# A two-hop graph network layer: ScalarE takes 16 rows of one more chunk from GpSimd's gather

## The chip, the cores and the metric

The kernel runs on one core of one Trainium2 chip. The metric is the device time of one execution in microseconds (us). Three executions of the kernel before took 5265.39, 5289.35 and 5291.42 us; their median is 5289.35 us. The profile is of another execution, which took 5276.54 us.

## The reference

A graph has 12,500 nodes with 64 features each and 212,500 edges with a type (64 types). Two hops are computed; after each, the features are normalised row by row and mixed into `res`, and a layer norm ends the work. The heart of it:

```python
def _hop(emb, head, tail, rel_e, W, N):
    a_input = jnp.concatenate([emb[head], emb[tail]], axis=-1)
    e = jnp.sum(a_input @ W * rel_e, axis=-1)
    e = jax.nn.leaky_relu(e, NEG_SLOPE)
    seg_max = jax.ops.segment_max(e, head, num_segments=N)
    ex = jnp.exp(e - seg_max[head])
    denom = jax.ops.segment_sum(ex, head, num_segments=N)
    alpha = ex / denom[head]
    agg = jax.ops.segment_sum(emb[tail] * alpha[:, None], head, num_segments=N)
    return agg + emb
```

So each edge needs one row of 64 floats (256 bytes) of its tail node, fetched by an index that only the data gives.

## The kernel before, in words

**The setup stage** (to about 811 us) sorts the edges by head on the chip, on VectorE with help of TensorE and ScalarE. Its end makes small tables. At L531 VectorE writes `spans`, which holds for each of 56 groups the byte offsets of the 128 tail rows of the group's last chunk. SyncE then writes tables to DRAM, in this order on one queue: `marks_d` (L261), `tails_d` from `spans` (L262: 128 partitions by 56 values of 4 bytes, transposed, so each value is a write of its own), `links` (L264) and `first_ix` (L265). After that SyncE waits until all have landed (the semaphore metaw), and a barrier over all engines ends the stage. GpSimd meanwhile makes 24 early gathers for hop 0 (L119).

**The main stage** of a hop goes over 55 groups (NGRP) of 32 chunks (CG) of 128 edges. In step g the engines work on two groups: on the logits of group g and on the sums of group g-1.

- GpSimd fetches tail rows with one indirect DMA per chunk (L796): 128 rows of 256 bytes into `G`. From group 2 on it skips chunk 31. It may fetch for group g once ScalarE has scaled those chunks of group g-2 (`sc_ok`).
- The 128 rows of chunk 31 are fetched by plain DMAs of one row each, whose address comes from a register (`row_loads`, L732). SyncE issues rows 0 to 79, ScalarE rows 80 to 127. Each engine first fetches a list of offsets from `tails_d` (L737, L869), one group ahead.
- TensorE makes `psX` from one-hot edge types and a window of a product table (L811 to L814), and `psY`, the weighted rows summed by head (L860).
- VectorE makes one-hot heads (L928) and types (L911) for eight chunks at a time, waits for the eight gathers, multiplies `psX` by the one-hots and rows to get a logit column (L944), does the segment maximum over small tiles (L951 to L968), and adds `psY` to `acc` (L985), from chunk 16 of a step on.
- ScalarE has in a step the following order: the 48 row loads for group g (L732), the next list (L869), the exponential `arow` (L886, after VectorE's `dec` at chunk 6), `wS` and `aS` (L890, L891, after TensorE's L855), and 32 scalings of fetched rows (L899), which both TensorE's L860 and later gathers wait for.

VectorE waits for groups of eight gathers by the semaphores `gath`; at chunk 31 it waits for SyncE's and ScalarE's row loads of that group.

After 55 groups the hop's closing stage normalises the rows; at the end of hop 0 it also builds the new product table and GpSimd makes 36 early gathers for hop 1. Then the main stage runs again, and the last closing stage writes the output.

Of the kernel before, what the change touches and what calls it, by code (L numbers as in the profile page):

```python
# [6 lines left out]
def gnn_kernel(nc, x, src, dst, etype, rel, W, out):  # L7
# [3 lines left out]
    L = 128  # L11
    N, D = x.shape
# [22 lines left out]
    CG = 32  # L35
# [7 lines left out]
    firsts = nc.dram_tensor("firsts", [COLS], f32, kind="Internal").ap()  # L43
    lasts = nc.dram_tensor("lasts", [COLS + 1], f32, kind="Internal").ap()
    links_d = nc.dram_tensor("links", [NGRP + 1, 2, CG], f32, kind="Internal").ap()
    tails_d = nc.dram_tensor("tails_d", [(COLS // CG) * L], i32, kind="Internal").ap()
    first_ix = nc.dram_tensor("first_ix", [NGRP + 1, CG], i32, kind="Internal").ap()

    ctx = ExitStack()
    with ctx:  # L50
# [72 lines left out]
        with ExitStack() as s0:  # L123
# [21 lines left out]
            hraw, traw, yraw = (raw[:, k * COLS:(k + 1) * COLS] for k in range(3))  # L145
            ixt = sb(s0, "ixt", [L, 2 * CG], i32)
            firstb = sb(s0, "firstb", [L, CHUNKS])
            spans = sb(s0, "spans", [L, COLS // CG], i32)
            eT = sb(s0, "eT", [D, 4 * L])
            w1 = sb(s0, "w1", [D, 3, D])  # L150
            wT = sb(s0, "wT", [D, 4, D])
# [78 lines left out]
            @block.sync  # L230
            def _(sp):
                sp.wait_ge(fill, 5)

                for raw_t, given, there in ((hraw, src, heads_in), (traw, dst, edges), (yraw, etype, edges)):
                    rows = given.rearrange("(p c) -> p c", c=RC)
                    for p0, p1 in ((0, 112), (112, RP)):
                        sp.dma_start(raw_t[p0:p1, 0:RC], rows[p0:p1, :]).then_inc(there, 16)
                sp.dma_start(w1[:, 0, :], W[D:2 * D, :]).then_inc(wloads, 16)
                sp.dma_start(w1[:, 1, :], W[0:D, :]).then_inc(wloads, 16)
                sp.dma_start(w1[0:T, 2, :], rel).then_inc(wloads, 16)  # L240
                halves = ((0, NB // 2), (NB // 2, NB))
                for b0, b1 in ((0, NB // 2), (NB // 2, NB - 1)):
                    sp.dma_start(rows_of(b0, b1), x[b0 * L:b1 * L, :].rearrange("(b p) d -> p b d", p=L)).then_inc(xloads, 16)
                sp.dma_start(rows_of(NB - 1, NB)[0:N - (NB - 1) * L, 0, :], x[(NB - 1) * L:N, :]).then_inc(xloads, 16)
                sp.wait_ge(xloads, 48)
                for b0, b1 in halves:
                    sp.dma_start(tab[0].rearrange("(b p) d -> p b d", p=L)[:, b0:b1, :], rows_of(b0, b1)).then_inc(zrow, 16)
                sp.wait_ge(zrow, 32)
                sp.wait_ge(typ_ok, 1)
                sp.dma_start(types_lin.rearrange("(b p e) -> p b e", p=L, e=L), typb[:, :, :]).then_inc(metaw, 16)  # L250
                sp.wait_ge(ends_ok, 1)
                sp.dma_start(firsts.rearrange("(a c) -> a c", a=1), headO[0:1, :]).then_inc(ends_out, 16)
                sp.dma_start(lasts[1:COLS + 1].rearrange("(a c) -> a c", a=1), headO[L - 1:L, :]).then_inc(ends_out, 16)
                sp.dma_start(lasts[0:1].rearrange("(a b) -> a b", b=1), none[:, :]).then_inc(ends_out, 16)
                sp.wait_ge(ends_out, 48)
                sp.dma_start(firstb[:, :], firsts[0:CHUNKS].partition_broadcast(L)).then_inc(first_in, 16)
                sp.dma_start(chain[:, 0, :], firsts[0:CHUNKS + CG].rearrange("(g r) -> g r", r=CG)).then_inc(ends_in, 16)
                sp.dma_start(chain[:, 1, :], lasts[1:CHUNKS + CG + 1].rearrange("(g r) -> g r", r=CG)).then_inc(ends_in, 16)
                sp.dma_start(chain[:, 2, :], lasts[0:CHUNKS + CG].rearrange("(g r) -> g r", r=CG)).then_inc(ends_in, 16)
                sp.wait_ge(marked, 1)  # L260
                sp.dma_start(marks_d.rearrange("(b p) w -> p b w", p=L), marks[:, :, :]).then_inc(metaw, 16)  # L261
                sp.dma_start(tails_d.rearrange("(k l) -> l k", l=L), spans[:, :], allow_slow_non_contiguous=True).then_inc(metaw, 16)  # L262
                sp.wait_ge(chain_ok, 1)
                sp.dma_start(links_d, chain[:, 4:6, :]).then_inc(metaw, 16)  # L264
                sp.dma_start(first_ix, chix[:, :]).then_inc(metaw, 16)  # L265
                sp.wait_ge(metaw, 80)
# [81 lines left out]
            def _(dve):  # L348
# [179 lines left out]
                nc.vector.tensor_scalar(headO[:, :], kO[:, :, :].rearrange("p b c -> p (b c)").bitcast(u16), float(-KOFF), None, ALU.add).then_inc(ends_ok, 1)  # L528
                at.link(nc.vector.tensor_copy(ix[:, :], payO[:, :, :].rearrange("p b c -> p (b c)")))
                at.link(nc.vector.tensor_scalar(ix[:, :], ix[:, :], T.bit_length() - 1, None, ALU.logical_shift_right))  # L530
                nc.vector.tensor_scalar(spans[:, :], ix[:, CG - 1:COLS:CG], (4 * D).bit_length() - 1, None, ALU.logical_shift_left)  # L531
                nc.vector.memset(marks[:, :, 2 * L:2 * L + 1], NEG)
                nc.vector.memset(marks[:, :, 3 * L:MW], NEG)
                nc.vector.tensor_scalar(marks[:, :, 0:L], payT, float(N * T) - 0.5, NEG, ALU.is_ge, ALU.mult)
# [124 lines left out]
        PAIRS = (NGRP - 1) // 2  # L659
        assert NGRP % 2  # L660
        SPR = 80
        NG = 7
        NS = NB // NG
        serial = count()
# [12 lines left out]
        for hop in range(HOPS):  # L677
# [4 lines left out]
            with ExitStack() as s2:  # L682
# [5 lines left out]
                fp = sb(s2, f"fp{hop}", [1, 2, CG], i32)  # L688
                fd = sb(s2, f"fd{hop}", [1, 2, CG], i32)
                tails = sb(s2, f"tails{hop}", [1, 2, L], i32)  # L690
                tailsA = sb(s2, f"tailsA{hop}", [1, 2, L], i32)
                logit = sb(s2, f"logit{hop}", [L, 2, CG])
                lT = sb(s2, f"lT{hop}", [CG, L])
                fw = sb(s2, f"fw{hop}", [CG, L])
# [28 lines left out]
                LISTS = [hop * (USES[0] - 1), hop * USES[1]]  # L723
                flat = tab[hop].rearrange("n d -> (n d)").bitcast(u8)

                def row_loads(eng, offsets, p, r0, r1, landed):
                    for r in range(r0, r1, 16):
                        regs = [eng.alloc_register(f"tail{next(serial)}") for _ in range(16)]
                        eng.reg_load(regs, offsets[0:1, p, r:r + 16])
                        for j, reg in enumerate(regs):  # L730
                            at = eng.snap(reg, donate=True, min_val=0, max_val=4 * D * N)
                            eng.dma_start(G[r + j:r + j + 1, p, CG - 1, L:L + D].bitcast(u8), flat[bass.ds(at, 4 * D)].rearrange("(a d) -> a d", a=1)).then_inc(landed, 16)  # L732

                @block.sync
                def _(sp):
                    def fetch_list(g, p):
                        sp.dma_start(tails[0:1, p, :], tails_d[bass.ds(g * L, L)].rearrange("(a l) -> a l", a=1)).then_inc(sp_list[p], 16)  # L737
                    fetch_list(2, 0)
                    sp.dma_start(tb[:, 0, :], types_lin[0:HL].partition_broadcast(2 * T)).then_inc(tbl[0], 16)
                    sp.dma_start(fp[0:1, 0, :], first_ix[0:1, :]).then_inc(fpl[0], 16)  # L740
# [41 lines left out]
                @block.gpsimd  # L782
                def _(gp):
                    def step(g, p, k, logits, sums):
                        if not logits:
                            return
                        for u in range(CG):
                            if not reached(g, 2) and CG * g + u < EARLY[hop] or u == CG - 1 and reached(g, 2):
                                continue
                            if u == 0:  # L790
                                gp.wait_ge(ix_ok, hop * (NGRP + 1) + g + 1)
                            if u % 8 == 0 and reached(g, 2):
                                gp.wait_ge(sc_ok, C0 + CG * (g - 2) + u + 8)
                            if reached(g, 2) and u % 8 == 0:
                                gp.sem_inc(pool_turns, 1)
                            nc.gpsimd.indirect_dma_start(  # L796
                                G[:, p, u, L:L + D], None, tab[hop], bass.IndirectOffsetOnAxis(ap=ixs[:, p, u:u + 1], axis=0)).then_inc(gath[p][u // 8], 16)
                    steps(gp, step)

                @block.tensor  # L800
# [63 lines left out]
                def _(act):  # L864
# [1 line left out]
                    nc.scalar.copy(acc[:, :], zcol[0:V, 0:1].to_broadcast([V, WIDE])).then_inc(acc0, 1)  # L866

                    def fetch_list(g, p):
                        act.dma_start(tailsA[0:1, p, SPR:L], tails_d[bass.ds(g * L + SPR, L - SPR)].rearrange("(a l) -> a l", a=1)).then_inc(act_list[p], 16)  # L869
                    fetch_list(2, 0)  # L870

                    def step(g, p, k, logits, sums):
# [1 line left out]
                            return  # L874
                        pq, q = 1 - p, g - 1
                        if logits and reached(g, 2):
                            act.wait_ge(act_list[p], 16 * (LISTS[p] + k))
                            act.sem_inc(act_turns, 1)
                            act.wait_ge(sc_ok, C0 + CG * (g - 1))
                            act.sem_inc(act_turns, 1)  # L880
                            row_loads(act, tailsA, p, SPR, L, act_rows[hop][p])
                            fetch_list(g + 1, 1 - p)
                        act.wait_ge(d_ok, G0 + q + 1)
# [15 lines left out]
                            nc.scalar.activation(wr[:, h, v % 16, 0:D], G[:, pq, v, L:L + D], ACT.Copy, scale=wS[:, pq, v:v + 1]).then_inc(sc_ok, 1)  # L899
                    steps(act, step)  # L900
                    for p in range(2):
                        act.wait_ge(act_list[p], 16 * (LISTS[p] + USES[p] - 1 + p))
                        act.wait_ge(act_rows[hop][p], 16 * (L - SPR) * (USES[p] - 1))

                @block.vector
                def _(dve):
# [7 lines left out]
                    def step(g, p, k, logits, sums):  # L914
# [7 lines left out]
                        for u in range(CG):  # L922
                            if logits:
# [14 lines left out]
                                        dve.wait_ge(gath[p][j], 128 * (hop * USES[p] + k + 1))  # L938
                                if u % 2 == 0:
                                    dve.wait_ge(x_ok, X0 + CG * g + u + 2)  # L940
                                if u == CG - 1 and reached(g, 2):
                                    dve.wait_ge(sp_rows[hop][p], 16 * SPR * k)
                                    dve.wait_ge(act_rows[hop][p], 16 * (L - SPR) * k)
                                nc.vector.tensor_tensor_reduce(junk[:, u % 8, :], psX[:, u % 8, 0:L + D], G[:, p, u, :], 1.0, 0.0,  # L944
                                                               ALU.mult, ALU.add, logit[:, p, u:u + 1]).then_inc(lg_ok, 1)
                            if not sums:
# [345 lines left out]
```

## Time and profile before

| what | value |
|---|---|
| median of three executions | 5289.35 us |
| lowest and highest of them | 5265.39, 5291.42 us |
| profiled execution, its own time | 5276.54 us |
| span of the profile, first to last instruction | 5274.8 us |
| TensorE busy | 3052.7 us (58%) |
| VectorE busy | 4002.1 us (76%) |
| ScalarE busy | 1359.7 us (26%) |
| GpSimd busy | 3302.2 us (63%) |
| setup stage | to about 811 us |
| main stage of hop 0, of hop 1 | about 812 to 2945 us, 3057 to 5175 us |
| mean granted TensorE clock | 0.711 of full speed |

The busy times are sums over the whole span, so they hide what each stage waits for. Instructions that only issue a DMA from SyncE or ScalarE do not count as busy; they stand in the timeline under SPq and ACTq. Between two of GpSimd's gathers the profile shows a gap with the releaser "issue", in which the engine waited for nothing that is recorded.

### The profile page before, as it was taken

Reading aid. Unit: us, or ns where it says so; the run is one execution under the profiler, and the core shown is the slowest. Engines: PE = TensorE matmul, PEld = TensorE weight load, DVE = VectorE, ACT = ScalarE, POOL = GpSimd, SP = SyncE. Lnnn points to the kernel's source line nnn. Section 1 sums busy time; section 2 is a strip of 40 time slices with the busy share of each in tenths; the row PEclk is TensorE's granted clock in tenths of the full one; section 3 lists DMA queues with packets and bytes.
Section 4 is the critical chain, followed back from the end, with each engine's and each line's share of the span. In section 5 each row is a group of like instructions: output and inputs, shape, how many; then the busy total and the mean of one; then the engine's idle time right before and its main releaser. Section 6 shows DMA issues by size and latency. Waiting matters only on the chain. (4 is left out here: it accounts for less than half of the span.)

```text
span 5274.8 us, 117884 instructions
## 1 busy us (share of the span) xinstructions
PE 3052.7 (58%) x23511; PEld 2511.0 (48%) x23525; DVE 4002.1 (76%) x14104; ACT 1359.7 (26%) x5118; POOL 3302.2 (63%) x3527
## 2 busy tenths in 40 slices
PE   2333215666666666666666766666666666666662
PEld 0221104555555555555555445555555555555552
DVE  8999986777777777777777677777777777777776
ACT  3444322212212122121221531221211212112125
POOL 0000016777777777777777277777777777777774
PEclk9655556776777777777677677777777777777775
DMA  3000014222222222222222522222222222222223
GB/s 69 0 0 0 0 34 65 58 58 54 58 58 57 59 54 58 58 54 61 55 58 58 104 67 58 58 58 58 54 58 58 58 58 54 58 58 58 58 54 76
DMA packets 292582, 280.80 MB, mean 53 GB/s; under 512 B 199817, under 2 KB 208341, under 8 KB 291886
## 3 DMA queue, kind: packets, MB, share of 16 engines
q0 software_dynamic: 109248, 112.09, 11.3%
q1 hardware_dynamic: 172246, 159.84, 10.8%
q8 instruction: 223, 3.65, 0.3%
q14 instruction: 473, 3.87, 0.2%
q10 hardware_dynamic: 10392, 1.34, 0.2%
HBM read 256.86 MB, written 16.12 MB: 52 GB/s over the span
## 5 line engine op out<-in xcount | busy, mean ns | idle before, releaser
L796 POOL DMA_INDIRECT G<-rows,ixs x3354 | 3180.0, 948 | 1038.7 <-issue 998.4
L811 PE MATMUL psX<-PT,oht 128*128 x3532 | 961.0, 272 | 1262.3 <-DVE logit L944 1115.7
L944 DVE CUSTOM_DVE_ANT_0 junk<-psX,G 128x192 f32<-128x192 f32 x3520 | 1158.5, 346 | 621.3 <-DMA G<-rows,ixs 606.0
L985 DVE SCALAR_TENSOR_TENSOR acc<-acc,aS,psY 65x128 f32 x3520 | 1207.4, 343 | 462.6 <-issue 120.1
L860 PE MATMUL psY<-G,wr 128*65 128x128 f32 x7040 | 1424.6, 339 | 116.1 <-DVE acc L985 99.3
L811 PEld LDWEIGHTS psX<-PT,oht 128*128 128x128 bf16 x3532 | 428.3, 121 | 1456.5 <-issue 1440.3
L860 PEld LDWEIGHTS psY<-G,wr 128*65 128x65 f32 x7040 | 1008.7, 180 | 189.4 <-issue 180.3
L814 PE MATMUL psX<-v2lo,oht 128*128 128x128 bf16 x3532 | 966.2, 274 | 0.0
L813 PE MATMUL psX<-v,oht 128*128 128x128 bf16 x3532 | 965.9, 273 | 0.0
L812 PE MATMUL psX<-PTlo,oht 128*128 x3532 | 951.3, 269 | 0.8
L899 ACT ACTIVATE wr<-G,wS 128x64 f32<-128x64 f32 x3520 | 862.9, 333 | 0.0
L886 ACT ACTIVATE arow<-dec 1x32 f32<-1x32 f32 x110 | 25.1, 228 | 2907.8 <-DVE dec L964 2907.8
L119 POOL DMA_INDIRECT G<-rows,ixs x60 | 66.9, 1116 | 859.1 <-DVE ixs L521 755.7
L928 DVE TENSOR_TENSOR G<-psI,offs 128x1024 f32<-128x1024 f32 x440 | 532.3, 1210 | 0.0
L812 PEld LDWEIGHTS psX<-PTlo,oht 128*128 128x128 bf16 x3532 | 428.2, 121 | 62.4 <-issue 3.6
L814 PEld LDWEIGHTS psX<-v2lo,oht 128*128 128x128 bf16 x3532 | 450.4, 128 | 0.0
L813 PEld LDWEIGHTS psX<-v,oht 128*128 128x128 bf16 x3532 | 434.7, 123 | 0.0
L944 DVE DVE_READ_ACCUMULATOR2_ANT logit<- 128x1 f32 x3520 | 272.6, 77 | 0.0
L911 DVE TENSOR_SCALAR oht<-tb,tcol 128x1024 bf16<-128x1024 bf16 x444 | 232.5, 524 | 23.6 <-DMA tb<-types_lin 8.0
L603 ACT COPY held<-pay 128x896 f32<-128x896 f32 (+2 forms) x151 | 140.1, 929 | 355.6 <-DVE pay L414 311.3
L407 DVE COPY_PREDICATED pay<-swap,pay 128x896 f32<-128x896 uint16 (+1 forms) x129 | 150.9, 1172 | 7.1 <-ACT held L603 2.2
L339 PE MATMUL psK<-identb,keys 128*128 128x128 bf16 x322 | 38.6, 309 | 202.6 <-DVEq L440 202.6
(181 smaller groups left out, 2385.8 us busy)
## 6 DMA issues: line engine op xcount, KB each, us to landing
G<-rows SPq DMA_DIRECT2D x8480, 0.2 KB
tb<-types_lin SPq DMA_DIRECT2D x222, 512.0 KB
G<-rows ACTq DMA_DIRECT2D x5088, 0.2 KB
G<-rows,ixs POOLq DMA_INDIRECT x3414
G<-rows SPq DMA_DIRECT2D x28, 224.0 KB, 4.8
res<-rows SPq DMA_DIRECT2D x28, 224.0 KB, 4.8
mt<-marks_d SPq DMA_DIRECT2D x110, 48.1 KB
rows<-G SPq DMA_DIRECT2D x2, 1568.0 KB, 12.8
```

Of the source, the lines that this page charges most:

```text
L407: last = nc.vector.copy_predicated(lo(pay), m, hi(pay))
L796: nc.gpsimd.indirect_dma_start(G[:, p, u, L:L + D], None, tab[hop], bass.IndirectOffsetOnAxis(ap=ixs[:, p, u:u + 1], axis=0)).then_inc(gat ...
L811: nc.tensor.matmul(x[:, 0:L], piece, PT[:, bass.ds(first, L)], start=True, stop=False)
L812: nc.tensor.matmul(x[:, 0:L], piece, PTlo[:, bass.ds(first, L)], start=False, stop=True)
L813: nc.tensor.matmul(x[:, L:2 * L], piece, v2[:, :], start=True, stop=False)
L814: nc.tensor.matmul(x[:, L:2 * L], piece, v2lo[:, :], start=False, stop=True).then_inc(x_ok, 1)
L860: nc.tensor.matmul(psY[:, v % 8, :], wr[:, v // 16, v % 16, :], G[:, pq, v, 0:L], start=True, stop=True).then_inc(y_ok, 1)
L899: nc.scalar.activation(wr[:, h, v % 16, 0:D], G[:, pq, v, L:L + D], ACT.Copy, scale=wS[:, pq, v:v + 1]).then_inc(sc_ok, 1)
L911: nc.vector.tensor_scalar(oht[:, piece, :, :].rearrange("t a e -> t (a e)"), tb[:, half, off:off + 8 * L], tcol[:, :], None, ALU.is_equal) ...
L928: link(nc.vector.tensor_tensor(G[:, p, u:u + 8, 0:L], psI[:, 0:L].unsqueeze(1).to_broadcast([L, 8, L]), offs[:, bass.ds(CG * g + u, 8)].un ...
L944: nc.vector.tensor_tensor_reduce(junk[:, u % 8, :], psX[:, u % 8, 0:L + D], G[:, p, u, :], 1.0, 0.0, ALU.mult, ALU.add, logit[:, p, u:u + ...
L985: nc.vector.scalar_tensor_tensor(spot, spot, aS[:, pq, v:v + 1], psY[:, v % 8, :], ALU.mult, ALU.add).then_inc(acc_ok, 1)
```

## The change

Chunk 30 of each group from group 2 on is split. GpSimd's gather of it takes rows 0 to 111; ScalarE fetches rows 112 to 127 one by one, ahead of its 48 rows of chunk 31. For that, `spans` and `tails_d` hold the offsets of chunk 30 beside those of chunk 31, twice as many values; ScalarE fetches a second list of 16 offsets per group; and VectorE's wait for ScalarE's rows moves from chunk 31 to chunk 30.

```diff
-    tails_d = nc.dram_tensor("tails_d", [(COLS // CG) * L], i32, kind="Internal").ap()
+    tails_d = nc.dram_tensor("tails_d", [(COLS // CG) * 2 * L], i32, kind="Internal").ap()
...
-            spans = sb(s0, "spans", [L, COLS // CG], i32)
+            spans = sb(s0, "spans", [L, COLS // CG, 2], i32)
...
-                sp.dma_start(tails_d.rearrange("(k l) -> l k", l=L), spans[:, :], allow_slow_non_contiguous=True).then_inc(metaw, 16)
+                sp.dma_start(tails_d.rearrange("(k l) -> l k", l=L), spans[:, :, :].rearrange("l g two -> l (g two)"), allow_slow_non_contiguous=True).then_inc(metaw, 16)
...
-                nc.vector.tensor_scalar(spans[:, :], ix[:, CG - 1:COLS:CG], (4 * D).bit_length() - 1, None, ALU.logical_shift_left)
+                nc.vector.tensor_scalar(spans[:, :, :], ix[:, :].rearrange("l (g u) -> l g u", u=CG)[:, :, CG - 2:CG], (4 * D).bit_length() - 1, None, ALU.logical_shift_left)
...
+        ACTX = 16
...
-                def row_loads(eng, offsets, p, r0, r1, landed):
+                def row_loads(eng, offsets, p, r0, r1, landed, u=CG - 1, at0=0):
...
-                        eng.reg_load(regs, offsets[0:1, p, r:r + 16])
+                        eng.reg_load(regs, offsets[0:1, p, at0 + r:at0 + r + 16])
...
-                            eng.dma_start(G[r + j:r + j + 1, p, CG - 1, L:L + D].bitcast(u8), flat[bass.ds(at, 4 * D)].rearrange("(a d) -> a d", a=1)).then_inc(landed, 16)
+                            eng.dma_start(G[r + j:r + j + 1, p, u, L:L + D].bitcast(u8), flat[bass.ds(at, 4 * D)].rearrange("(a d) -> a d", a=1)).then_inc(landed, 16)
...
-                        sp.dma_start(tails[0:1, p, :], tails_d[bass.ds(g * L, L)].rearrange("(a l) -> a l", a=1)).then_inc(sp_list[p], 16)
+                        sp.dma_start(tails[0:1, p, :], tails_d[bass.ds((2 * g + 1) * L, L)].rearrange("(a l) -> a l", a=1)).then_inc(sp_list[p], 16)
...
+                            r = L - ACTX if u == CG - 2 and reached(g, 2) else L
                             nc.gpsimd.indirect_dma_start(
-                                G[:, p, u, L:L + D], None, tab[hop], bass.IndirectOffsetOnAxis(ap=ixs[:, p, u:u + 1], axis=0)).then_inc(gath[p][u // 8], 16)
+                                G[0:r, p, u, L:L + D], None, tab[hop], bass.IndirectOffsetOnAxis(ap=ixs[0:r, p, u:u + 1], axis=0)).then_inc(gath[p][u // 8], 16)
...
-                        act.dma_start(tailsA[0:1, p, SPR:L], tails_d[bass.ds(g * L + SPR, L - SPR)].rearrange("(a l) -> a l", a=1)).then_inc(act_list[p], 16)
+                        act.dma_start(tailsA[0:1, p, SPR:L], tails_d[bass.ds((2 * g + 1) * L + SPR, L - SPR)].rearrange("(a l) -> a l", a=1)).then_inc(act_list[p], 16)
+                        act.dma_start(tailsA[0:1, p, L:L + ACTX], tails_d[bass.ds((2 * g + 1) * L - ACTX, ACTX)].rearrange("(a l) -> a l", a=1)).then_inc(act_list[p], 16)
...
-                            act.wait_ge(act_list[p], 16 * (LISTS[p] + k))
+                            act.wait_ge(act_list[p], 32 * (LISTS[p] + k))
...
+                            row_loads(act, tailsA, p, L - ACTX, L, act_rows[hop][p], CG - 2, ACTX)
                             row_loads(act, tailsA, p, SPR, L, act_rows[hop][p])
...
+                                if u == CG - 2 and reached(g, 2):
+                                    dve.wait_ge(act_rows[hop][p], 16 * (L - SPR + ACTX) * k)
                                 if u == CG - 1 and reached(g, 2):
                                     dve.wait_ge(sp_rows[hop][p], 16 * SPR * k)
-                                    dve.wait_ge(act_rows[hop][p], 16 * (L - SPR) * k)
```

## Rows read from the trace of the kernel before

**Rows 1.** Costliest groups on the page: busy, mean ns, then idle before and its releasers

```profile
L796 POOL DMA_INDIRECT G<-rows,ixs x3354 | 3180.0, 948 | 1038.7 <-issue 998.4
L944 DVE CUSTOM_DVE_ANT_0 junk<-psX,G 128x192 f32<-128x192 f32 x3520 | 1158.5, 346 | 621.3 <-DMA G<-rows,ixs 606.0
```

**Rows 2.** Waits of POOL over the whole span: us in total, times, longest

```profile
POOL G L796 <- issue: 998.4, 3257, 4.2
POOL G L796 <- ACT wr L899: 29.3, 96, 0.3
POOL G L796 <- POOLq L123: 11.0, 1, 11.0
```

**Rows 3.** Windows for line 796: both main stages, as long as GpSimd gathers

```profile
812.00:2922.00 2110.00, 1595.67 (x1683) 0.73 0.24 58
3057.00:5152.00 2095.00, 1584.29 (x1671) 0.73 0.23 58
```

**Rows 4.** Timeline of VectorE, one step apart: its wait at chunk 16 (start, us, line)

```profile
3629.31 0.36 DVE L944 CUSTOM_DVE_ANT_0 junk<-psX,G 128x192 f32<-128x192 f32 x1 [5.40 <-DMA G<-rows,ixs]
...
3668.20 0.36 DVE L944 CUSTOM_DVE_ANT_0 junk<-psX,G 128x192 f32<-128x192 f32 x1 [5.50 <-DMA G<-rows,ixs]
```

**Rows 5.** Source view of line 796: shortest, median and longest gather in ns

```profile
L796 POOL DMA_INDIRECT G<-rows,ixs x3354: 941/947/1192, 812.2 to 5150.5; - x198
```

**Rows 6.** Timeline of GpSimd, two gathers one after the other

```profile
3626.88 0.95 POOL L796 DMA_INDIRECT G<-rows,ixs  x1 [0.30 <-issue]
3628.14 0.94 POOL L796 DMA_INDIRECT G<-rows,ixs  x1 [0.30 <-issue]
```

**Rows 7.** Timeline of ScalarE and its queue (ACTq), from one scaling to the next

```profile
3625.33 3.92 ACT L899 ACTIVATE wr<-G,wS 128x64 f32<-128x64 f32 x16
3630.64 18.73 ACTq L732 DMA_DIRECT2D G<-rows  x48
3649.39 0.27 ACTq L869 DMA_DIRECT2D tailsA<-tails_d  x1
3655.91 0.23 ACT L886 ACTIVATE arow<-dec 1x32 f32<-1x32 f32 x1 [26.65 <-DVE dec L964]
3659.78 0.20 ACT L890 ACTIVATE wS<-psL 128x32 f32<-128x32 f32 x1 [3.64 <-PE psL L855]
```

**Rows 8.** Timeline of the end of the setup stage: SyncE's queue and GpSimd

```profile
776.53 0.38 SPq L261 DMA_DIRECT2D marks_d<-marks  x1
776.95 1.92 SPq L262 DMA_DIRECT2D tails_d<-spans  x1
778.92 19.35 SPq L264 DMA_DIRECT2D links<-chain  x1
798.31 0.39 SPq L265 DMA_DIRECT2D first_ix<-chix  x1
...
800.26 0.94 POOL L119 DMA_INDIRECT G<-rows,ixs  x1 [0.30 <-issue]
811.53 0.22 SPq L737 DMA_DIRECT2D tails<-tails_d  x1
...
812.19 0.95 POOL L796 DMA_INDIRECT G<-rows,ixs  x1 [10.99 <-POOLq L123]
```

**Rows 9.** Waits of SyncE's queue, 760 to 815 us

```profile
SPq L123 <- DMA first_ix<-chix: 11.0, 1, 11.0
```

**Rows 10.** DMA packets, MB and share in 785:788, 788:798, 798:800, 785:802 us, in order

```profile
q1 hardware_dynamic: 2831, 0.14, 149.7%
...
q1 hardware_dynamic: 3409, 0.01, 156.0%
...
q1 hardware_dynamic: 552, 0.00, 63.7%
...
q1 hardware_dynamic: 6967, 0.16, 132.1%
```

**Rows 11.** DMA issues of the page: what, count and KB each

```profile
tails_d<-spans SPq DMA_DIRECT2D x1, 28.0 KB
G<-rows ACTq DMA_DIRECT2D x5088, 0.2 KB
```

More of the change, by code:

```diff
@@ L690, in gnn_kernel @@
                 tails = sb(s2, f"tails{hop}", [1, 2, L], i32)
-                tailsA = sb(s2, f"tailsA{hop}", [1, 2, L], i32)
+                tailsA = sb(s2, f"tailsA{hop}", [1, 2, L + ACTX], i32)
                 logit = sb(s2, f"logit{hop}", [L, 2, CG])
@@ L901, in _ @@
                     for p in range(2):
-                        act.wait_ge(act_list[p], 16 * (LISTS[p] + USES[p] - 1 + p))
-                        act.wait_ge(act_rows[hop][p], 16 * (L - SPR) * (USES[p] - 1))
+                        act.wait_ge(act_list[p], 32 * (LISTS[p] + USES[p] - 1 + p))
+                        act.wait_ge(act_rows[hop][p], 16 * (L - SPR + ACTX) * (USES[p] - 1))
                 @block.vector
```

## The prediction

> **What bounds the kernel now.** I began with the costliest groups, because shares of busy time mislead here: VectorE has the largest share of any engine, yet its group at L944 sat idle 606.0 us for gathered rows, while GpSimd's gathers at L796 sat idle almost only for "issue", a gap that follows every gather [rows 1]. The waits of GpSimd say it again: of its idle time at L796, 998.4 us are "issue", and the 96 waits put down to ScalarE are no longer than the usual 0.3 us gap; the one real wait is 11.0 us, once, at the barrier ending the setup [rows 2]. So in a main stage GpSimd never waits for another engine. The windows give its pace: 1683 gathers in 2110 us and 1671 in 2095 us, 1.254 us each [rows 3], which is 0.947 us of work and 0.30 us of gap [rows 5, 6]. 31 gathers make a step of 38.9 us, and VectorE's waits at chunk 16, 38.89 us apart, show the same step, with 5.40 and 5.50 us in which VectorE has nothing to do [rows 4]. So the time of a main stage is the number of gathers times their pace, after whatever start the setup gives it.
>
> That is why I read the end of the setup next. SyncE issues the tables by 798.7 us and waits 11.0 us for the last to land [rows 8, 9]; GpSimd ended its early gathers at 801.20 and stood 10.99 us until 812.19 [rows 8]. What lengthens those writes delays every engine by as much, and nothing behind it gives that back, since GpSimd then runs without a pause.
>
> **The change part by part.**
>
> *The gather of 112 rows.* Groups 2 to 54 of both hops have it: 2 x 53 = 106 gathers. All gathers of the trace have 128 rows, so the price of a row must be bounded. From below nothing: the whole price may be fixed. From above all of the pace may go by rows: 1.254 x 16/128 = 0.157 us each, 16.6 us in all. Neither end is nearer than the other, since the gap of 0.30 us looks like a fixed part and the 0.947 us, hardly varying in 3354 gathers (941 to 947 ns for half of them), does not say what it is made of [rows 5, 6]. I take half, 0.078 us each: **-8.3 us**. A dearer gather isn't excluded; see the rivals.
>
> A rule speaks against this term. The Trainium skill (DMA: Bandwidth & Descriptors, "Anatomy of one DMA — SWDGE (gpsimd) path") says of descriptor generation that many descriptors can be emitted before the incremental cost shows. By that, 16 rows fewer would save nothing, and the sum would be higher by the whole term; no row here has another count of rows to weigh it.
>
> *The table of offsets.* L262 writes 128 x 56 values of 4 bytes, 28 KB [rows 11], as 7168 separate writes; the change makes it 14336. What do 7168 small writes cost? The hardware queue shows them. From 785 to 802 us it carried 6967 packets but only 0.16 MB [rows 10]. The first 2831 (with the last of `marks_d`) passed in 3 us, 944 per us. The next 3409 took 10 us, 341 per us, and 552 more took 2 us, 276 per us [rows 10]. Meanwhile the issue of `links`, 14 KB behind them on the queue, lasted 19.35 us [rows 8], so the queue was full. The added writes stand behind the present ones in the same full queue, so the nearest row is the middle stretch: 7168 / 341 = **+21.0 us**. The bounds are 7168/944 = 7.6 us and 7168/276 = 26.0 us. `links`, `first_ix` and the wait for landing come after and move whole; nothing covers this: GpSimd, TensorE, ScalarE and VectorE all stand at the barrier. VectorE's L531 doubles to 112 values per partition; the writes begin only after `marks`, seven instructions later, and I count under 0.1 us.
>
> *ScalarE's 16 loads.* Each issue costs 18.73/48 = 0.390 us [rows 7], so 16 take 6.2 us, and the second list 0.27 us and a gap of about 0.1: 6.6 us per step. ScalarE has free, from the end of its list fetch at 3649.66 to `arow` at 3655.91, 6.25 us [rows 7]. `arow` comes some 0.4 us late. Behind it ScalarE idles 3.64 us before `wS`, waiting for TensorE, which itself waits for VectorE [rows 7], so the delay ends there. Were that cover gone, the scalings would start late; but VectorE needs them from chunk 16 on, where it stands 5.4 us for gathers [rows 4], and GpSimd for the group after. In all more than 8 us of lateness would be needed. Cost: zero. In the trace ScalarE issues 5088 single rows [rows 11]; it would be 5088 + 106 x 16 = 6784.
>
> *The wait that moves.* VectorE now waits at chunk 30 for all 64 of ScalarE's rows. These are issued by about 3656 us in the step of rows 7, and chunk 30 of that step comes behind the wait that ends at 3668.20 [rows 4] by 14 more chunks, so at least 12 us after the last issue. Zero. Queued behind that wait are only two logits, and SyncE's queue keeps its order and its number of DMAs; it shares the 16 DMA engines, of which 24% is busy in the main stages [rows 3]. The extra 16 rows of 256 bytes per step change that by too little to hold up GpSimd. Zero.
>
> *Sum:* 21.0 - 8.3 = **+12.7 us**. Against the profiled execution's own 5276.54 us that is 5289.2 us. The three runs scatter from 5265.39 to 5291.42 with a median of 5289.35, so the profiled one is 12.8 us below the median; put on the median, the sum gives **5302.0 us**, +0.24%. About 0.5%, 26 us, is what a measurement of this kernel can tell from no change, so this is "no difference".
>
> **The rivals.**
>
> *A. The gather's price is fixed.* For it: pace and duration are very regular. Against: 128 rows are 128 addresses that something must compute. Then only the setup counts: +21.0 us, 5310.4 us. Chance 24%. The rule of the Trainium skill named above would have it so.
>
> *B. The gather's price goes all by rows, gap included.* Against: the gap stands after the work. 21.0 - 16.6 = +4.4 us, 5293.8 us. Chance 12%.
>
> *C. Slower by over 0.5%: the small writes slow down further.* Place: SyncE's queue between L262 and the barrier. Their rate fell from 944 to 341 to 276 per us [rows 10] and might go on falling with twice as many. It decides once the added part exceeds 26.4 + 8.3 = 34.7 us, a rate under 207 per us. At 138, half of the last one seen, it is 52 us: +43.6 us, 5333 us. Against: the last stretches have ever fewer small writes left and gathers catching up beside them. Chance 11%.
>
> *D. The shorter gather is dearer,* because another shape takes another way. The longest gather of the trace, 1.192 us against 0.947 [rows 5], is the nearest bound: 0.245 x 106 = 26 us, with the setup +47 us, 5336 us. Nothing in the trace speaks for it. Chance 5%.
>
> *E. ScalarE becomes the bound.* Its margin of over 8 us must go, so each of the 64 issues would have to cost 0.13 us more than the 0.390 of now; every us above it costs 106 us. Chance 2%, with a time above 5330 us.
>
> *F. The change does less than it says in the setup:* the added writes pass in the fast part or are hidden. Then -8.3 us plus at most the 7.6 us: 5281 to 5289 us. The full queue speaks against it. Chance 4%.
>
> **How the numbers follow.** The forecast case, setup +15 to +26 us and gather -4 to -12 us, has 42%; with A to F that is 100%. Its time is 5302. From the known bounds alone the sum runs from 7.6 - 16.6 = -9.0 us (5280) to +26.0 us (5315). The runs' scatter, 26 us for one kernel, is as large as these terms, so the low end goes down to 5272; the high end goes to 5328, which leaves out most of C, D and E. Slower by over 0.5% takes C, D and E, 18%, and 2% for scatter on top of A: 0.20. Faster by over 0.5% comes from no case, only from scatter on top of F and B: 0.04. The rest is 0.76.
>
> **What would show it.** In the profile after: (1) the issue of `links` near 40 us in place of 19.35 and the first L796 gather near 833 us in place of 812.19. (2) The mean pace of L796 down by 0.078 x 106 / 3354, about 2.5 ns; clearer, a second, shorter group of 106 gathers near 0.87 us, or pace after them. At 0.95 us A is right, at 0.79 B. (3) GpSimd still without waits, VectorE still 5 us idle at chunk 16. (4) ScalarE's 64 loads in about 25 us, `arow` released by its own engine and no longer by VectorE, `wS` still by TensorE. Wrong would be a first gather before 820 or after 840 us, waits of GpSimd for L899 above 0.3 us, or a step of another length than 38.8 us.

## The result, and the profile after

The changed kernel takes 5288.34 us on the median of 20 executions (5275.67 to 5301.49), the kernel before 5271.31 us on 20 (5265.39 to 5291.42). The ratio is 1.0026 with a 95% interval of 1.0016 to 1.0037: 8 to 20 us slower. The three executions shown ahead of the prediction lay high: their median was 18 us above that of 20. The profiled execution of the changed kernel took 5299.44 us, one of its slowest, so its span can't be set against that of before as it stands.

GpSimd first. The groups of the page and the source view (shortest, median, longest in ns) answer to [rows 1, 5]:

```profile
L798 POOL DMA_INDIRECT G<-rows,ixs x3354 | 3177.3, 947 | 1063.8 <-issue 1045.6
L949 DVE CUSTOM_DVE_ANT_0 junk<-psX,G 128x192 f32<-128x192 f32 x3520 | 1157.5, 346 | 624.9 <-DMA G<-rows,ixs 606.4
```

```profile
L798 POOL DMA_INDIRECT G<-rows,ixs x3354: 924/944/1177, 818.4 to 5173.8; - x198
```

The mean gather is 1 ns shorter (948 to 947), but that is no gain of the change: the median, 947 in this trace of before, is 944 in another of the same kernel (x_before), as here. The new shortest, 0.924 us, is of 112 rows; the gathers of 112 rows have a median of 0.928 us, 0.016 us below the 0.944 of all. VectorE waits 606 us for gathers as before, so GpSimd still sets the pace.

The timeline of SyncE's queue and GpSimd at the end of the setup, and of GpSimd at the end of the closing stage of hop 0, answers to [rows 8]:

```profile
776.36 1.92 SPq L262 DMA_DIRECT2D tails_d<-spans  x1
778.32 32.61 SPq L264 DMA_DIRECT2D links<-chain  x1
810.98 0.39 SPq L265 DMA_DIRECT2D first_ix<-chix  x1
817.77 0.22 SPq L738 DMA_DIRECT2D tails<-tails_d  x1
...
818.42 0.94 POOL L798 DMA_INDIRECT G<-rows,ixs  x1 [16.62 <-POOLq L123]
...
3056.64 0.94 POOL L119 DMA_INDIRECT G<-rows,ixs  x1 [0.30 <-issue]
3081.71 0.94 POOL L798 DMA_INDIRECT G<-rows,ixs  x1 [24.13 <-issue]
```

The issue of `links` grew by 13.3 us, but GpSimd's first gather by 6.2 us only, since the wait for the last landing shrank (11.0 us in [rows 9]):

```profile
SPq L123 <- DMA first_ix<-chix: 6.0, 1, 6.0
```

818.42 us is also below the 820 us that the prediction named as a sign of being wrong. The last timeline row holds a surprise: 24.13 us without a gather between the early gathers of hop 1 and its main stage; the same place took 4.23 us before. Start times in the two traces split the span like this (us):

| | first main gather | gathers of hop 0 | closing stage | gathers of hop 1 | rest |
|---|---|---|---|---|---|
| before | 812.19 | 2108.34 | 136.81 | 2093.19 | 124.27 |
| after | 818.42 | 2106.33 | 156.96 | 2092.13 | 123.86 |
| difference | +6.2 | -2.0 | +20.2 | -1.1 | -0.4 |

Closing stage here means from the start of the last gather of hop 0 to the start of the first main gather of hop 1. Of the 22.9 us between the two spans 20.2 are in that stage, where the change has no instruction. Windows of 10 us (busy time of PE, PEld, DVE, ACT, POOL, then the granted clock, DMA share, GB/s) show why. Before:

```profile
3000.00:3010.00 10.00, 8.58 (x24) 4.08 (x25) 5.27 (x11) 6.92 (x22) 2.24 (x3) 0.50 0.89 189
3010.00:3020.00 10.00, 8.99 (x35) 4.29 (x34) 6.37 (x8) 4.51 (x5) 7.68 (x8) 0.94 0.39 86
3030.00:3040.00 10.00, 8.76 (x40) 4.44 (x38) 7.01 (x8) 4.51 (x5) 7.56 (x9) 1.00 0.45 94
```

After:

```profile
2990.00:3000.00 10.00, 10.00 (x48) 5.72 (x46) 8.91 (x27) 9.95 (x64) 0.00 (x0) 0.64 1.13 228
3000.00:3010.00 10.00, 6.02 (x16) 2.70 (x15) 6.77 (x18) 8.43 (x38) 0.00 (x0) 0.54 0.94 202
3030.00:3040.00 10.00, 9.37 (x26) 4.44 (x26) 6.00 (x8) 2.59 (x4) 7.58 (x8) 0.50 0.35 74
3060.00:3070.00 10.00, 9.88 (x20) 3.80 (x21) 2.18 (x2) 2.72 (x4) 0.00 (x0) 0.50 0.00 0
```

TensorE makes the new product table there. Its granted clock stands on one of two levels. In the trace of before it went from half (1.2 GHz) to full clock (2.4 GHz) at about 3010 us; in the other one it rose for a moment before 3000 us, paused, fell back and stayed at half clock to the end, though busy 94 to 99%. One lot of the table (L1102 before, L1107 after) then takes 6.7 us in place of 4.0:

```profile
3030.60 1.77 PE L1102 MATMUL psQn<-eTn,wqp 64*128 64x512 f32 x4
3034.61 1.77 PE L1102 MATMUL psQn<-eTn,wqp 64*128 64x512 f32 x4
```

```profile
3039.64 3.35 PE L1107 MATMUL psQn<-eTn,wqp 64*128 64x512 f32 x4
3046.34 3.35 PE L1107 MATMUL psQn<-eTn,wqp 64*128 64x512 f32 x4
```

ScalarE, against [rows 7]:

```profile
3616.80 25.21 ACTq L733 DMA_DIRECT2D G<-rows  x64
3642.04 0.27 ACTq L871 DMA_DIRECT2D tailsA<-tails_d  x1
3642.34 0.28 ACTq L872 DMA_DIRECT2D tailsA<-tails_d  x1
3642.73 0.23 ACT L890 ACTIVATE arow<-dec 1x32 f32<-1x32 f32 x1 [27.33 <-issue]
3646.88 0.20 ACT L894 ACTIVATE wS<-psL 128x32 f32<-128x32 f32 x1 [3.92 <-PE psL L857]
```

64 loads at 0.394 us; `arow` now follows its own queue, and `wS` still waits 3.92 us for TensorE. The lateness ends there, as forecast.

### The profile page after: what moved, and what is told of

Same layout as the page of the kernel before. It is cut to its first block and busy times, and to the rows that moved or that the text cites. A ratio compares the mean times of both kernels' runs of the same rounds, so it can differ in the third digit from the quotient of the medians.

```text
span 5297.7 us, 121490 instructions
## 1 busy us (share of the span) xinstructions
PE 3042.7 (57%) x23511; PEld 2468.5 (47%) x23525; DVE 3995.1 (75%) x14104; ACT 1359.4 (26%) x5118; POOL 3299.6 (62%) x3527
## 5 line engine op out<-in xcount | busy, mean ns | idle before, releaser
L862 PE MATMUL psY<-G,wr 128*65 128x128 f32 x7040 | 1388.5, 333 | 135.6 <-DVE acc L990 120.5
L862 PEld LDWEIGHTS psY<-G,wr 128*65 128x65 f32 x7040 | 978.2, 176 | 217.7 <-issue 207.2
L815 PE MATMUL psX<-v,oht 128*128 128x128 bf16 x3532 | 954.4, 270 | 0.0
L814 PE MATMUL psX<-PTlo,oht 128*128 x3532 | 940.4, 266 | 0.7
L856 PE MATMUL psL<-arow,ones 1*65 1x32 f32 x220 | 43.3, 287 | 289.7 <-DVE arg L973 276.7
L856 PEld LDWEIGHTS psL<-arow,ones 1*65 1x65 f32 x220 | 31.8, 203 | 315.5 <-issue 299.7
## 6 DMA issues: line engine op xcount, KB each, us to landing
rows<-G SPq DMA_DIRECT2D x2, 1568.0 KB, 12.7
```

The costliest lines, as they stand in the source:

```text
L814: nc.tensor.matmul(x[:, 0:L], piece, PTlo[:, bass.ds(first, L)], start=False, stop=True)
L815: nc.tensor.matmul(x[:, L:2 * L], piece, v2[:, :], start=True, stop=False)
L862: nc.tensor.matmul(psY[:, v % 8, :], wr[:, v // 16, v % 16, :], G[:, pq, v, 0:L], start=True, stop=True).then_inc(y_ok, 1)
```

## The experiments

Three theories went in. 1: setup longer, gathers a little shorter, the closing stage's clock by chance. 2: the change brings the closing stage to half clock. 3 and 4, formed later: one part of it does. "Mean" is the mean of 12 timed executions; with a standard deviation of about 9.5 us in one kernel, a difference of two means has a standard error of 4 us, and "good to" below means that. Each trace is of one execution.

**Both kernels again.**

> The kernel before again, unchanged, for its scatter. Theory 1 (the change only lengthens the setup, by about 6 us, and shortens 106 gathers by 0.02 us each; TensorE's clock in the closing stage of hop 0 falls out by chance in every execution and is nothing of the change): ratio 1.000, first gather of the main stage at about 812 us, gathers from 812 us to the hop's last in about 2109 us, and a closing stage (last gather of hop 0 to first L796 gather of hop 1) of either about 136 us (half of it at the full clock) or up to about 156 us (all at the half clock). Theory 2 (the change itself brings the closing stage to the half clock, by what it moves): always about 136 us here.

> The changed kernel again, unchanged. Theory 1: ratio near 1.003, first gather of the main stage near 818 us, closing stage of hop 0 anywhere from 136 to 156 us. Theory 2: the closing stage again 156 us, as in the first profile of it.

x_before: ratio 1.0006 (0.9993 to 1.0020), mean 5278.1 us, first main gather 810.33 us, closing stage 145.7 us. x_after: 1.0028 (1.0014 to 1.0041), mean 5287.6, first gather 817.54, closing stage 144.9. So the closing stage scatters without the change: theory 2 falls in its strict form. The executions of x_before alone lie from 5267 to 5289 us.

**The table alone.** The edit is the four lines of the change on `tails_d` and `spans`, and the new place of each list:

```diff
-    tails_d = nc.dram_tensor("tails_d", [(COLS // CG) * L], i32, kind="Internal").ap()
+    tails_d = nc.dram_tensor("tails_d", [(COLS // CG) * 2 * L], i32, kind="Internal").ap()
-tails_d[bass.ds(g * L, L)]
+tails_d[bass.ds((2 * g + 1) * L, L)]
```

> The kernel before with the doubled table alone (14336 writes of 4 bytes in place of 7168; lists read at the new places; no further change). Theory 1: the setup's end moves as in the changed kernel, the issue of links takes about 32.6 us and the first main gather comes near 818 us; ratio 1.001 plus scatter (6 us of 5270). The prediction's step would have +21 us and a first gather near 833 us. Theory 2 says nothing of the setup; it would have the closing stage at 136 us if ScalarE's loads are its cause, at 156 us if the table is.

Ratio 1.0021 (1.0007 to 1.0035), mean 5284.2 us. Its timeline:

```profile
778.44 34.51 SPq L264 DMA_DIRECT2D links<-chain  x1
813.00 0.39 SPq L265 DMA_DIRECT2D first_ix<-chix  x1
...
819.56 0.94 POOL L796 DMA_INDIRECT G<-rows,ixs  x1 [17.65 <-POOLq L123]
```

Four traces with the single table (before, x_before, e2_short, e7_warm) start the main stage at 812.19, 810.33, 809.22 and 809.05 us, five with the double one (after, x_after, this, e4_spare, e8_after_warm) at 818.42, 817.54, 819.56, 817.55 and 817.74. The means are 8.0 us apart (7.9 with e3_all64, single table, 810.45 us). That is the table's price, and its part of the change is shown.

**The short gather alone,** and a longer lever for the price of a row. The first leaves out rows 112 to 127 of chunk 30, the second half the rows of every chunk:

```diff
+                            r = L - 16 if u == CG - 2 and reached(g, 2) else L    # e2_short
+                            r = L // 2 if reached(g, 2) else L                    # e3_all64
-                                G[:, p, u, L:L + D], None, tab[hop], bass.IndirectOffsetOnAxis(ap=ixs[:, p, u:u + 1], axis=0))
+                                G[0:r, p, u, L:L + D], None, tab[hop], bass.IndirectOffsetOnAxis(ap=ixs[0:r, p, u:u + 1], axis=0))
```

> The kernel before with the shorter gather alone: chunk 30 of each group from group 2 on is gathered for 112 rows, and rows 112 to 127 are left out, nobody fetches them. Theory 1: main stages shorter by 53 x 0.02 = 1.1 us each, ratio 0.9996 plus scatter, closing stage 136 to 156 us by chance. The prediction's step would have -8.3 us, 0.9984. Setup as before, first main gather near 812 us.

> The kernel before with every gather from group 2 on cut to 64 of its 128 rows (rows 64 to 127 are left out). It measures the price of a row over a longer lever: theory 1, 0.02 us per 16 rows as in the changed profile, gives 0.87 us per gather in place of 0.945 and a pace of 1.17 us, main stages of about 1970 us. The prediction's half share would give 0.078 x 4 = 0.31 us less per gather, pace 0.94 us, and VectorE as the bound; a price that goes all by rows still more.

e2_short: ratio 0.9999 (0.9989 to 1.0009), shortest gather 0.924 us. e3_all64, in its source view:

```profile
L797 POOL DMA_INDIRECT G<-rows,ixs x3354: 893/900/1197, 810.4 to 5030.7; - x198
```

Half the rows make a gather 0.044 us shorter (0.944 to 0.900), 0.7 ns a row; the gap of 0.30 us stays. Its one execution took 5157.37 us, 114 us less over 3286 gathers, 0.035 us each; but its closing stage was a long one, 158.2 us, and its two main stages (2039.3 and 2022.7 us) are 134 us shorter than those of x_before (2106.0 and 2090.2), 0.041 us each. So both the prediction's half share and theory 1's straight line from 0.02 us were too high: nearly the whole price of a gather is fixed.

**ScalarE's loads alone.** Full gather; the 16 rows go to a spare tile:

```diff
-                            r = L - ACTX if u == CG - 2 and reached(g, 2) else L
+                            r = L
+                            to = G[r + j:r + j + 1, p, u, L:L + D] if u == CG - 1 else spare[r + j:r + j + 1, p, 0, :]
```

> The changed kernel with the full gather of 128 rows in chunk 30; ScalarE's 16 further loads go to a spare tile, so that their issue, their list and the wait at chunk 30 stay. Theory 1: as the changed kernel but 1 us slower per main stage, ratio 1.0015 plus scatter; arow late by its own queue, no wait of GpSimd for the scalings. Theory 3: closing stage of hop 0 145 us or more, ratio near 1.003. Rival E of the prediction (ScalarE's issues become the bound) would show main stages above 2110 us.

Ratio 1.0018 (1.0004 to 1.0032), mean 5283.8 us, no more than the table alone (5284.2), good to 4. Main stages 2107.6 and 2092.1 us, closing stage 136.4. The rival in which ScalarE is the bound is out. But the traces show a small price that the means can't tell. The main stages of e1_table, without the loads, are 2105.3 and 2090.3 us, 4.1 less in sum, and GpSimd's gathers are busy for 4.0 us less. The first line is of e1_table, the second of e4_spare:

```profile
L796 POOL DMA_INDIRECT G<-rows,ixs x3354 | 3174.6, 947 | 1044.7 <-issue 997.5
L800 POOL DMA_INDIRECT G<-rows,ixs x3354 | 3178.6, 948 | 1045.6 <-issue 1025.1
```

The median gather is 0.944 us in both; e4_spare has 131 gathers of over 0.98 us, e1_table 95. The seven traces of kernels with ScalarE's 16 loads have 104 to 147 such gathers, the ten without them (e3_all64, whose gathers differ, left out) 68 to 107. What these gathers take beyond 0.945 us adds up to 12.5 us on the mean of the seven and 8.6 us on that of the ten. So the loads cost about 3.9 us by lengthening some of GpSimd's gathers; by what path is not shown.

**The table's price taken out.** `tails_d` is laid out by partition, so it is written as 128 runs, and each list is read with a stride; e5 is the kernel before, e6 the changed one:

```diff
-                sp.dma_start(tails_d.rearrange("(k l) -> l k", l=L), spans[:, :], allow_slow_non_contiguous=True).then_inc(metaw, 16)
+                sp.dma_start(tails_d.rearrange("(l k) -> l k", l=L), spans[:, :]).then_inc(metaw, 16)
-                        sp.dma_start(tails[0:1, p, :], tails_d[bass.ds(g * L, L)].rearrange("(a l) -> a l", a=1)).then_inc(sp_list[p], 16)
+                        sp.dma_start(tails[0:1, p, :], tails_d.rearrange("(l k) -> k l", l=L)[bass.ds(g, 1), :], allow_slow_non_contiguous=True).then_inc(sp_list[p], 16)
```

> The kernel before with the table laid out by partition: tails_d is written as 128 rows of 56 values in place of 7168 single values, and each list is read with a stride. Theory 1 (small writes hold the barrier): no full queue, issue of links under 1 us, and the first main gather comes when GpSimd's 24 early gathers are done, about 801 us plus a barrier, 803 us in place of about 811; ratio 0.9985. Theory 3 (the added single-row loads of ScalarE are what keeps TensorE at the half clock for longer in the closing stage of hop 0): closing stage 137 to 146 us here. If the reads with a stride cost ScalarE or SyncE time, it shows as waits of VectorE for list or rows.

> The changed kernel with the same layout by partition (128 rows of 112 values). It takes the table's price out of the change. Theory 1: first main gather as in e5_rows, about 803 us, and the rest of the change worth -2 us: ratio to the kernel before 0.998, within scatter equal to e5_rows. Theory 3: closing stage of hop 0 145 us or more, and ratio above that of e5_rows by 0.001 to 0.002.

e5_rows: 0.9985 (0.9970 to 1.0001), median 5264.44, mean 5269.2 us. Its setup:

```profile
778.51 1.27 SPq L264 DMA_DIRECT2D links<-chain  x1
...
802.90 0.94 POOL L796 DMA_INDIRECT G<-rows,ixs  x1 [3.40 <-POOLq L123]
```

Without the small writes the barrier falls when the early gathers are done, 7 us sooner. e6_after_rows has the same start (802.18 us) and main stages, ratio 1.0001 (0.9986 to 1.0015), but a mean of 5275.4 us, 6.2 above e5_rows, and a closing stage of 153.0 us against 136.5.

**Holding TensorE's clock.** Idle bf16 matmuls into unused PSUM in the pauses around the closing stage of hop 0, for the kernel before (e7) and the changed one (e8):

```diff
+                        for _ in range(30):
+                            nc.tensor.matmul(psL[:, 384:512], identb[:, :], identb[:, :], start=True, stop=True)
...
+                        warm(8 if 1 <= g <= 8 else 0)    # in rows(g); warm(3) in first_off
```

> The kernel before with idle matmuls of TensorE (bf16, 128 columns, into an unused corner of PSUM) in the pauses around the closing stage of hop 0: 30 at the end of the main stage, 8 ahead of each of the first row transposes, 3 ahead of each first_off. What it tests: that the scatter of all these kernels is TensorE's granted clock in that stage. If so, the clock there is 1.0 from about 2965 us on, the closing stage is the same in every execution and shorter than the 136.8 us of the fastest seen, by up to 20 us; the highest of the runs lies within 10 us of the lowest. If the added matmuls do not lift the clock, they cost 0.1 us each where TensorE is the bound: closing stage 5 to 10 us longer, scatter as before. Main stages and setup unchanged in both.

> The changed kernel with the same idle matmuls. With the clock of the closing stage pinned, the difference to e7_warm is the change alone. Theory 1 (setup +7.9 us, gathers -2 us, the rest chance): +6 us against e7_warm, and the same closing stage. Theory 3 (the change makes the closing stage longer by itself, through ScalarE's single rows or through what it leaves in flight): +13 us or more against e7_warm. If the clock is not pinned, this run cannot tell them apart.

It failed. e7_warm: 5270.59 to 5300.04 us, ratio 1.0011 (0.9994 to 1.0027), closing stage 140.4 us in its trace; e8_after_warm 1.0016 (1.0000 to 1.0031), 158.8 us. The windows of e7_warm:

```profile
2950.00:2960.00 10.00, 6.41 (x90) 5.45 (x87) 6.02 (x20) 2.34 (x19) 0.00 (x0) 0.98 0.62 127
2960.00:2970.00 10.00, 6.53 (x39) 4.82 (x39) 7.83 (x23) 9.02 (x59) 0.00 (x0) 0.50 1.28 219
2990.00:3000.00 10.00, 9.91 (x39) 5.52 (x37) 7.61 (x22) 9.93 (x60) 0.00 (x0) 0.50 0.57 125
3000.00:3010.00 10.00, 9.22 (x39) 4.63 (x40) 6.97 (x11) 6.33 (x9) 4.85 (x5) 0.97 0.67 143
```

The clock fell at 2960 us for all that. So this pair can't tell the theories apart. The difference of means, 5.4 us, good to 4, is in line with theory 1's 6 us.

**Which part lengthens the closing stage?** Four kernels on one chip, the table by partition in all: e5 and e6 once more, e12 with e4's spare tile, e13 with e2's short gather.

> The kernel before with the table by partition once more, as the base of this set on one chip. Theory 1 (the closing stage's clock is chance): mean of its runs some 5 to 8 us above the time that a closing stage of 137 us gives (5261 us), as e5_rows.

> The changed kernel with the table by partition once more. Theory 1: mean within 3 us of e5_again (in the first set the mean was 6 us above it). Theory 3 (ScalarE's 16 further single rows lengthen the closing stage's part at the half clock in more executions): mean 5 to 8 us above e5_again.

> As e6_again, but with the full gather and ScalarE's 16 further rows put into a spare tile. Theory 3: as e6_again, 5 to 8 us above e5_again on the mean. Theory 4 (only the short gather brings it, by moving the end of the main stage against the clock's changes): as e5_again. Theory 1: as e5_again.

> As e5_again, but with the gather of chunk 30 cut to 112 rows and rows 112 to 127 left out. Theory 4: as e6_again, 5 to 8 us above e5_again on the mean. Theories 1 and 3: as e5_again, less 2 us for the gathers.

| kernel | ratio (95%) | mean us | closing stage in its trace |
|---|---|---|---|
| e5_again | 0.9991 (0.9976 to 1.0006) | 5271.1 | 136.7 |
| e6_again | 0.9990 (0.9975 to 1.0005) | 5276.2 | 152.6 |
| e12_rows_spare | 0.9988 (0.9972 to 1.0003) | 5272.6 | 156.9 |
| e13_rows_short | 0.9982 (0.9966 to 0.9997) | 5268.5 | 136.7 |

The whole change is 5.1 us above its base, after 6.2 in the first set: together 5.7, good to about 3. Neither part alone shows that (+1.5 and -2.6, each good to 4), and the ratios, formed against the executions of the kernel before beside each, are equal in this set. The 5.7 us hold the 3.9 us of ScalarE's loads less some 1.7 us for the gathers, so 3.5 us, good to 3, are left for the closing stage.

The traces say more than the means, if with one execution each. A closing stage of 144.9 us or more stands in six of the seven traces with ScalarE's loads (e4_spare is the other), but in only two of the eleven without (x_before and e3_all64). All six show what the first trace of the changed kernel showed: between 52 and 73 us after the last gather the clock rises for 3 to 14 us, falls back, and stays at half for 51 us at least. Of the other twelve e3_all64 alone does. e12_rows_spare, 156.9 us, has the loads without the short gather. That points at the loads, but e4_spare, 136.4 us, has them too, and the means of neither kernel bear it out.

**Why the added writes are cheap.** One edit, `EARLY = [8, 36]` for `[24, 36]`, takes GpSimd's gathers out of the way of the writes; e14 has the double table, e15 the single one.

> The doubled table of e1_table with 8 early gathers in place of 24, so that GpSimd is done before the small writes begin (about 781 us); 16 gathers move behind the barrier and cost some 20 us there, so only the setup is to be compared. Theory A (the small writes go slowly because the gathers' rows share the 16 DMA engines with them; after the gathers they passed at 686 per us in place of 363): 14336 writes in about 21 us from 785 us, the issue of links ends near 800 us in place of 813, first main gather near 808 us in place of 819. Theory B (the rate has nothing to do with the gathers): issue of links 34 us and first main gather near 819 us, as in e1_table.

> The kernel before with 8 early gathers. Theory A: 7168 writes from 785 us in about 11 us, issue of links near 10 us in place of 19.35, first main gather near 799 us in place of 812. Theory B: issue of links 19 us, first main gather near 810 us. In theory A the 7168 further writes of e14 cost 10 us against this kernel; in theory B 8 us.

```profile
778.88 33.32 SPq L264 DMA_DIRECT2D links<-chain  x1
...
820.50 0.94 POOL L796 DMA_INDIRECT G<-rows,ixs  x1 [40.60 <-POOLq L123]
```

That is e14; e15 follows:

```profile
778.96 18.26 SPq L264 DMA_DIRECT2D links<-chain  x1
...
808.28 0.94 POOL L796 DMA_INDIRECT G<-rows,ixs  x1 [28.30 <-POOLq L123]
```

Theory A falls: the issue of `links` ends as late without the gathers. Yet the gathers are not without effect. The two first gathers are 12.2 us apart in place of 8.0: e15 starts 1 to 4 us before the other kernels with the single table, e14 1 to 3 us after the others with the double one. And in 800:808 us the hardware queue carried 100 packets in e15 against 628 in before, so beside the gathers the last writes of the single table trail behind. With one execution each, how much of the table's price the gathers cover stays open. The packets of the hardware queue in the changed kernel, for 788:798 and 802:810 us, say that the rate isn't constant, 363 and then 686 per us, where I had carried one rate on:

```profile
q1 hardware_dynamic: 3633, 0.01, 141.2%
...
q1 hardware_dynamic: 5489, 0.02, 129.2%
```

In e14 the same stretches ran at 383 and 527 per us, so it rises without the gathers too. Why stays open.

## Why the prediction was right and wrong, point by point

The forecast of +12.7 us (+0.24%) stands beside a measured +0.26%, 13.7 us. That is luck: the table was put 13.0 us too high, the gain of the gathers 6.6 us too high, and ScalarE's loads, some 3.9 us, at nothing; with a rest of 3.5 us that no term explains, these nearly cancel.

- **What bounds the kernel: right.** GpSimd's pace and VectorE's 606 us of waits are unchanged.
- **The table: place right, size wrong.** The writes do hold the barrier, as e1_table and e5_rows show; whether the gathers beside them cover a part stays open (e14, e15). But +21.0 us was 2.6 times the measured 8.0. The step that failed first is "the nearest row is the middle stretch": a rate over 10 us of a queue that was later seen at 686 per us; the issue of `links` grew by 13.3 us, which is 539 added writes per us. The second is that the wait for landing would "move whole": it shrank from 11.0 to 6.0 us. That the low bound of 7.6 us came close is chance, since its 944 per us, a stretch that holds packets of `marks_d` too, was not the rate. The forecast issue of `links` near 40 us was 32.6, the first gather 818 in place of 833 us.
- **The gather: wrong in size.** Half the pace was put on rows, -8.3 us; by the trace it is 0.016 x 106 = -1.7 us, and by e3_all64's 0.7 ns a row -1.2 us. Rival A, a fixed price, was nearly right here: halving the rows moved a gather from 0.944 to 0.900 us. The rule of the Trainium skill cited there (DMA: Bandwidth & Descriptors, "Anatomy of one DMA — SWDGE (gpsimd) path"), that many descriptors can be emitted before the incremental cost shows, would make the term nothing. The trace nearly agrees: 16 rows fewer saved 0.016 us.
- **ScalarE's loads and the moved wait: the cover right, the price wrong.** ScalarE did not become the bound and the moved wait costs nothing that e4_spare shows. But the step by which 16 more rows change the DMA engines' load "by too little to hold up GpSimd" failed: the longer gathers cost some 3.9 us, more than the 1.7 us that the shorter ones give back. `arow` was late by more than the 0.4 us forecast in the step shown (1.3 us after `dec`), and the cover of 3.9 us held.
- **The closing stage: missing.** The prediction gave the scatter of 26 us a place in its range and never asked what makes it. It is in good part TensorE's clock in the closing stage of hop 0, 20 us between two traces. The three sized terms give 8.0 - 1.7 + 3.9 = +10.2 us, inside the interval of 8 to 20 us. The other 3.5 of the measured 13.7 us may be scatter, or the closing stage being long more often with the change. That the change causes this is not settled: six traces of seven against two of eleven speak for ScalarE's loads, the means of e4_spare and e12_rows_spare do not show it, and the 3.5 us left between e5 and e6 are hardly more than their uncertainty.
- **The time of 5302.0 us** was 13.7 above the measured median: its base, the median of three executions, lay 18.0 us above that of twenty.

## What to carry to other kernels

Ask of a gather what it costs with half the rows before moving rows off it: here 0.041 us of 1.25 went with half the rows, and the single-row loads that took the rows over cost more than that gave. Taking away whole gathers should pay, but no run here shows it. A table written value by value ahead of a barrier is paid by every engine; writing it by partition gave back 7 us of setup, and that version (e5_rows, ratios 0.9985 and 0.9991, intervals that reach 1.0001 and 1.0006) is the best whole kernel here, if not clearly told from the one before. And before summing terms of a few us, look in the trace for what scatters by more than they do.

## What was not expected of the hardware

With TensorE busy 94 to 99% of every 10 us from 3010 to 3070 us, the granted clock stayed at its half level in one trace, while another with the same matmuls had the full level from 3010 us on. In e7_warm 30 idle matmuls ahead of that stage, and more in the pauses, did not keep it up. Full of writes of 4 bytes, the hardware queue passed 338 (x_before) to 383 (e14_table_early8) packets per us from 788 to 798 us, with and without gathers beside them. And with 16 more single-row loads a step from ScalarE's queue, the gathers of over 0.98 us ran 12.5 us in all beyond the usual length, against 8.6 us without.
